# First weights and rows loaded and split in the phase before, decay rows stored by step, taps in two buffers

### Which function is being tuned?

```python
proj = jnp.einsum('bld,pd->blp', hidden_states, in_proj_w)   # hidden_states: normalised rows
gate = proj[..., :I]
hbc = proj[..., I:I + CONV_DIM]
dt = proj[..., -H:]
...
for k in range(K):                                           # K = 4 taps
    conv = conv + pad[:, k:k + L, :] * conv_weight[:, k]
xBC = jax.nn.silu(conv)
...
dt_p = jax.nn.softplus(dt + dt_bias)
A = -jnp.exp(A_log)
dA = jnp.exp(dt_p * A)                                       # the decay rows
def step(state, inp):
    dA_t, dtx_t, B_t, C_t = inp
    state = state * dA_t[..., None, None] + dtx_t[..., None] * B_t[:, :, None, :]
    y_t = jnp.einsum('bhpn,bhn->bhp', state, C_t)
...
yn = yn * jax.nn.silu(gate)
out = jnp.einsum('bli,di->bld', yn, out_proj_w)
```

### What does the change do?

The buffers of the first rows, weights, taps and the eight identity blocks, with their semaphores, move to a class `Ahead` that lives over both phases. Their loads are issued at the start of `step_phase`, and the six pieces of `wx` are split there. `dat` is stored as [group, step of 128 tokens, 8 heads x 128] by eight transfers, so that one slot's decay rows are one run of 4 KB. `cp` has one buffer for each half of a group's slots, loaded at slots 1 and 5 in place of slot 3. Cut to its core:

```diff
+class Ahead:
+    def __init__(self, nc, S, ctx):
+        def sb(n, s, d=F32):
+            return ctx.enter_context(nc.sbuf_tensor("m_" + n, s, d))
+        self.xn = sb("xn", [P, 2, KD, HT], F32R)
+        self.wx = sb("wx", [P, 2, XBC, KD * P], F32R)
+        self.sacc = sb("sacc", [P, SLOTS, DM])
+        self.cp = sb("cp", [P, 2, XBC, 5])
+        self.eye8 = sb("eye8", [P, HPG, P])
...
 # step_phase, SyncE
+            def load_xn(b):
+                for s in range(4 * b, 4 * b + 4):
+                    sp.dma_start(ahead.xn[:, :, :, s * P:(s + 1) * P].bitcast(F32),
+                                 xnt_dram[s].rearrange("p a (k t) -> p a k t", k=KD)).then_inc(ahead.xn_ld[b], 16)
             sp.dma_start(al[:], alog_dram.partition_broadcast(P)).then_inc(ld, 16)
             sp.dma_start(masks[:], S.masks_dram).then_inc(ld, 16)
+            sp.dma_start(ahead.sacc[:, 0:2, :], wx_dram[0, 0:2].rearrange("j p c -> p j c")).then_inc(ahead.first_ld[0], 16)
+            sp.dma_start(ahead.sacc[:, 2:XBC, :], wx_dram[0, 2:XBC].rearrange("j p c -> p j c")).then_inc(ahead.first_ld[1], 16)
+            load_xn(0)
+            for b in range(2):
+                sp.dma_start(ahead.cp[:, b, :, :], cp_dram[0]).then_inc(ahead.cp_ld[b], 16)
+            sp.dma_start(ahead.eye8[:], S.eye8_dram).then_inc(ahead.eye_ld, 16)
+            sp.dma_start(ahead.sacc[:, XBC:, :], wg_dram[0, :, 0:SLOTS - XBC, :]).then_inc(ahead.first_ld[2], 16)
+            load_xn(1)
             sp.wait_ge(dtc, 5)
-            sp.dma_start(dat_dram, dat[:].rearrange("h a t -> h (a t)")).then_inc(out, 16)
+            for g in range(GROUPS):
+                sp.dma_start(dat_dram[g].rearrange("a (h t) -> h a t", h=HPG), dat[g * HPG:(g + 1) * HPG, :, :]).then_inc(out, 16)
...
-            sp.wait_ge(out, 32)
+            sp.wait_ge(out, 16 * (GROUPS + 1))
+        @block.gpsimd
+        def _(pool):
+            pool.wait_ge(v, 11)
+            for j in range(XBC):
+                pool.wait_ge(ahead.w_hi, j + 1)
+                pool.tensor_tensor(ahead.wx[:, 1, j, :], ahead.sacc[:, j, :], ahead.wx[:, 0, j, :].bitcast(F32),
+                                   ALU.subtract).then_inc(ahead.w_lo, 1)
...
 # step_phase, ScalarE, after the activation that gives an
+            for j in range(XBC):
+                act.wait_ge(ahead.first_ld[0 if j < 2 else 1], 16)
+                act.activation(ahead.wx[:, 0, j, :], ahead.sacc[:, j, :], ACT.Copy).then_inc(ahead.w_hi, 1)
...
 # ssm_phase, SyncE
             def load_dab(hf, g, s):
-                sp.dma_start(dab[:, s % 2, :].rearrange("p (h t) -> p h t", h=HPG),
-                             dat_dram[bass.ds(g * HPG, HPG), bass.ds(hf * HT + s * P, P)].partition_broadcast(P))\
-                    .then_inc(dab_ld[s % 2], 16)
+                sp.dma_start(dab[:, s % 2, :], dat_dram[g, hf * SLOTS + s].partition_broadcast(P)).then_inc(dab_ld[s % 2], 16)
...
             def prologue():
-                sp.dma_start(sacc[:, 0:2, :], wx_dram[0, 0:2].rearrange("j p c -> p j c")).then_inc(first_ld[0], 16)
-                load_xn(0, 0)
-                sp.dma_start(sacc[:, 2:XBC, :], wx_dram[0, 2:XBC].rearrange("j p c -> p j c")).then_inc(first_ld[1], 16)
-                sp.dma_start(cp[:], cp_dram[0]).then_inc(cp_ld, 16)
-                sp.dma_start(eye8[:], S.eye8_dram).then_inc(eye_ld, 16)
-                sp.dma_start(sacc[:, XBC:FIRST, :], wg_dram[0, :, 0:FIRST - XBC, :]).then_inc(first_ld[2], 16)
...
                 load_dab(0, 0, 2)
-                load_xn(0, 1)
...
                 if kind != "last":
-                    if s == 3:
-                        plain_wait(sp, eye_ld, 16, ctap, 3 * XBC * (q + 2) + 1)
-                        sp.dma_start(cp[:], cp_dram[gn]).then_inc(cp_ld, 16)
+                    if s % 4 == 1:
+                        plain_wait(sp, eye_ld, 16, ctap, 3 * XBC * (q + 1) + 1)
+                        sp.dma_start(cp[:, s // 4, :, :], cp_dram[gn]).then_inc(cp_ld[s // 4], 16)
...
 # ssm_phase, GpSimd's prologue
-                for i in range(WP):
+                for i in range(XBC, WP):
                     low_piece(None, i)
...
 # ssm_phase, ScalarE's prologue
-                for i in range(XBC):
-                    high_piece(None, i)
-                act.wait_ge(cp_ld, 16)
+                act.wait_ge(cp_ld[0], 16)
```

More of the change, by code:

```diff
@@ L262, in _, with step_phase @@
             walk(pe, step, lambda n, i, k: project(n, k))
-def step_phase(nc, S, dtr, alog_dram, par_dram, dat_dram):
+class Ahead:
[7 more added lines that the diff above has]
+        self.eye8 = sb("eye8", [P, HPG, P])
+        self.eye_ld = S("m_eye_ld")
+        self.cp_ld = [S(f"m_cp_ld{i}") for i in range(2)]
+        self.xn_ld = [S(f"m_xn_ld{i}") for i in range(2)]
+        self.first_ld = [S(f"m_first_ld{i}") for i in range(3)]
+        self.w_hi, self.w_lo = S("m_w_hi"), S("m_w_lo")
+def step_phase(nc, S, dtr, alog_dram, par_dram, dat_dram, ahead, xnt_dram, wx_dram, wg_dram, cp_dram):
     with ExitStack() as ctx:
@@ L379, with ssm_phase @@
 X_SPLIT, G_SPLIT = {2: (0, 1), 3: (2, 3), 4: (4, 5)}, {5: (0, 1), 6: (2, 3)}
-def ssm_phase(nc, S, xnt_dram, wx_dram, wg_dram, ow_dram, cp_dram, d_dram, par_dram, dat_dram, s_dram, q_src, q_dst):
+def ssm_phase(nc, S, ahead, xnt_dram, wx_dram, wg_dram, ow_dram, cp_dram, d_dram, par_dram, dat_dram, s_dram, q_src, q_dst):
     with ExitStack() as ctx:
@@ L395, in sem @@
             return S("m_" + n)
-        xn = sb("xn", [P, 2, KD, HT], F32R)
-        wx = sb("wx", [P, 2, XBC, KD * P], F32R)
+        xn, wx, sacc, cp, eye8 = ahead.xn, ahead.wx, ahead.sacc, ahead.cp, ahead.eye8
+        eye_ld, cp_ld, xn_ld, first_ld, w_hi, w_lo = ahead.eye_ld, ahead.cp_ld, ahead.xn_ld, ahead.first_ld, ahead.w_hi, ahead.w_lo
         wg = sb("wg", [P, 2, KD, 512], F32R)
@@ L401, in ssm_phase @@
         raw = sb("raw", [P, 2, DM + 1])
-        cp = sb("cp", [P, XBC, 5])
         par = sb("par", [P, 2, 4, 4, HPG])
@@ L408, in ssm_phase @@
         dec = sb("dec", [P, 2, HPG * P])
-        eye8 = sb("eye8", [P, HPG, P])
         xs, dtx, xw, xd = (sb(n, [P, 2, 512]) for n in ("xs", "dtx", "xw", "xd"))
@@ L419, in ssm_phase @@
         half = sb("half", [P, 1])
-        sacc = sb("sacc", [P, SLOTS, DM])
         q_w, q_mask = (sb(n, [P, 2, QB, BLK]) for n in ("q_w", "q_mask"))
@@ L427, in ssm_phase @@
         p_gate, p_turn, p_bg, p_yi, p_ye, p_ou = (ps(n) for n in ("p_gate", "p_turn", "p_bg", "p_yi", "p_ye", "p_ou"))
-        eye_ld, cp_ld = sem("eye_ld"), sem("cp_ld")
-        xn_ld = [sem(f"xn_ld{i}") for i in range(2)]
         raw_ld = [sem(f"raw_ld{i}") for i in range(2)]
-        first_ld = [sem(f"first_ld{i}") for i in range(3)]
-        w_hi, w_lo, o_lo = sem("w_hi"), sem("w_lo"), sem("o_lo")
+        o_lo = sem("o_lo")
         par_ld = [sem(f"par_ld{i}") for i in range(2)]
@@ L705, in conv @@
                     dve.scalar_tensor_tensor(out=cv[:, b, j, d:SEQ], in0=p_in[j % 2][:, 0:SEQ - d],
-                                             scalar=cp[:, j, 3 - d:4 - d], in1=cv[:, b, j, d:SEQ],
+                                             scalar=cp[:, b, j, 3 - d:4 - d], in1=cv[:, b, j, d:SEQ],
                                              op0=ALU.mult, op1=ALU.add).then_inc(ctap, 1)
@@ L871, in evac @@
                 act.wait_ge(yi_done, free + 1)
-                act.activation(cv[:, b, j, :], p_in[j % 2][:], ACT.Identity, bias=cp[:, j, 4:5], scale=cp[:, j, 3:4])\
+                act.activation(cv[:, b, j, :], p_in[j % 2][:], ACT.Identity, bias=cp[:, b, j, 4:5], scale=cp[:, b, j, 3:4])\
                     .then_inc(cev, 1)
@@ L939, in extra @@
                         if what == "x":
-                            if s == 4:
-                                act.wait_ge(cp_ld, 16 * it + 32)
+                            if j == 0:
+                                act.wait_ge(cp_ld[1 - b], 16 * (it + b) + 16)
                             evac(q + 1, j, 1 - b, u)
@@ L1782, in program @@
         par = dram("par", [GROUPS, P, NT, 4, HPG])
-        dat = dram("dat", [HEADS, T])
+        dat = dram("dat", [GROUPS, NT, HPG * P])
+        stay = ctx.enter_context(ExitStack())
+        ahead = Ahead(nc, S, stay)
         with nc.sbuf_tensor("dtr", [P, NT, HEADS], F32) as dtr, S.reused():
             norm_phase(nc, S, ins["x"], xnt, "n0_", ins["wdt"], (ins["dt_bias"],), dtr)
-            step_phase(nc, S, dtr, ins["A_log"], par, dat)
+            step_phase(nc, S, dtr, ins["A_log"], par, dat, ahead, xnt, ins["wx"], ins["wg"], ins["cp"])
         x0 = ins["x"].rearrange("(a p) d -> a p d", p=P)
@@ L1790, in program @@
         dq_all = dram("dq", [QPIECES, P, QB * BLK])
-        ssm_phase(nc, S, xnt, ins["wx"], ins["wg"], ins["ow"], ins["cp"], ins["D"], par, dat, s0, ins["w123"], dq_all)
+        ssm_phase(nc, S, ahead, xnt, ins["wx"], ins["wg"], ins["ow"], ins["cp"], ins["D"], par, dat, s0, ins["w123"], dq_all)
+        stay.close()
         flat = dq_all.rearrange("n p k -> (n p k)")
```

### What did one profiled run look like?

One profiled execution on the slowest core, in us unless ns is written; L12 is line 12 of the kernel. 1 busy time (PEld: TensorE's weight loads), 2 busy tenths in 40 slices (PEclk: granted clock), 3 DMA queues, 4 the chain that ended last, 5 costly groups with the idle time before them and its releaser, 6 DMA issues. The chain is left out here.

```text
span 2803.3 us, 42139 instructions
## 1 busy us (share of the span) xinstructions
PE 2558.0 (91%) x12392; PEld 2037.3 (73%) x12392; DVE 2010.1 (72%) x2639; ACT 1410.8 (50%) x2379; POOL 1555.9 (56%) x1279
## 2 busy tenths in 40 slices
PE   6479999999999999999999999999978999999997
PEld 5257777777777777777777777777756888877775
DVE  5468888888888887888888888888863354454433
ACT  2246666666666666666666666566652221231211
POOL 1137786777877777687787878777660000140000
PEclk9889999999999999999999999999998999999999
DMA  5443433344353446444333333534215313332311
GB/s 183 130 94 76 82 77 81 66 84 75 67 81 81 84 68 144 93 69 80 81 84 67 74 78 65 97 68 82 64 47 160 106 56 106 99 99 90 90 39 54
DMA packets 276145, 239.56 MB, mean 85 GB/s; under 512 B 24592, under 2 KB 215184, under 8 KB 275872
## 3 DMA queue, kind: packets, MB, share of 16 engines
q1 hardware_dynamic: 274352, 232.97, 37.3%
q0 software_dynamic: 1712, 5.56, 0.7%
HBM read 196.67 MB, written 41.81 MB: 85 GB/s over the span
## 5 line engine op out<-in xcount | busy, mean ns | idle before, releaser
L652 POOL TENSOR_TENSOR m_q_acc<-m_q_acc,m_q_mask 128x576 f32<-128x576 f32 x448 | 654.0, 1460 | 376.1 <-ACT m_q_mask L910 332.1
L60 PE MATMUL m_p_in<-m_xn,m_wx 128*128 128x512 f32 x2304 | 565.9, 397 | 43.6 <-DMA m_xn<-xnt 23.2
L60 PEld LDWEIGHTS m_p_in<-m_xn,m_wx 128*128 128x128 f32 x2304 | 428.9, 190 | 139.7 <-DVE m_cv L705 23.6
L705 DVE SCALAR_TENSOR_TENSOR m_cv<-m_p_in,m_cp,m_cv 128x511 f32<-128x511 f32 (+2 forms) x576 | 426.2, 744 | 47.5 <-ACT m_cv L872 33.7
L60 PE MATMUL m_p_ou<-m_ow,m_yt 128*128 128x512 f32 x1536 | 402.7, 412 | 28.1 <-DVE m_ow L778 21.3
L60 PE MATMUL m_p_gate<-m_wg,m_xn 128*128 128x512 f32 x1536 | 377.4, 395 | 0.7 <-ACT m_sg L884 0.7
L905 ACT ACTIVATE m_q_mask<-m_q_w 128x576 f32<-128x576 f32 x448 | 303.1, 677 | 140.0 <-POOL m_q_acc L652 86.7
L60 PEld LDWEIGHTS m_p_ou<-m_ow,m_yt 128*128 128x128 f32 x1536 | 289.3, 195 | 92.6 <-DVE m_ow L778 21.0
L714 DVE TENSOR_TENSOR_SCAN m_dec<-m_dab,m_eye 128x1024 f32<-128x1024 f32 x128 | 340.6, 2661 | 0.2 <-DMA m_dab<-dat 0.2
L1064 PEld LDWEIGHTS m_p_yi<-m_dtx,m_dec 128*128 128x128 f32 x2048 | 245.6, 193 | 122.3 <-DVE m_dec L730 77.8
L60 PEld LDWEIGHTS m_p_gate<-m_wg,m_xn 128*128 128x128 f32 x1536 | 286.3, 189 | 60.2 <-ACT m_sg L884 1.1
(11 more groups left out here) (193 smaller groups left out, 3812.7 us busy)
## 6 DMA issues: line engine op xcount, KB each, us to landing
m_dab<-dat SPq DMA_DIRECT2D x128, 512.0 KB, 14.6
m_raw<-in_wx_dram SPq DMA_DIRECT2D x90, 256.0 KB, 5.9
m_raw<-in_ow_dram SPq DMA_DIRECT2D x64, 256.5 KB, 8.2
t_xn<-xnt SPq DMA_DIRECT2D x32, 512.0 KB, 6.4
m_raw<-in_wg_dram SPq DMA_DIRECT2D x62, 256.0 KB, 3.7
m_q_w<-in_w_dram SPq DMA_DIRECT2D x32, 288.0 KB, 6.9
dq<-m_q_res SPq DMA_DIRECT2D x32, 288.0 KB, 6.2
xnt<-n_xh SPq DMA_DIRECT2D x16, 512.0 KB, 2.9
```

Source lines behind the costliest of these rows:

```text
L60: last = pe.matmul(out, stat(a, k), mov(b, k), start=(n == 0), stop=(n == 3 * kt - 1))
L652: pool.tensor_tensor(q_acc[:], q_acc[:], q_mask[:, j % 2, :, :], ALU.subtract).then_inc(q_add, 1)
L705: dve.scalar_tensor_tensor(out=cv[:, b, j, d:SEQ], in0=p_in[j % 2][:, 0:SEQ - d], scalar=cp[:, j, 3 - d:4 - d], in1=cv[:, b, j, d:SEQ], op ...
```

### What were the times without the change?

| what | before |
| --- | --- |
| time, median of 3 | 2807.58 us |
| profiled execution: time, span | 2805.15 us, 2803.3 us |
| TensorE busy | 2558.0 us (91%) |
| VectorE busy | 2010.1 us (72%) |
| ScalarE busy | 1410.8 us (50%) |
| GpSimd busy | 1555.9 us (56%) |
| DMA | 239.56 MB in 276145 packets, 215184 of them from 512 B to under 2 KB |
| TensorE busy from 109 to 170 us | 31.77 of 61.00 us |
| TensorE busy from 300 to 1000 us | 662.59 of 700.00 us |

### What was expected?

It took TensorE's waits for data, at the recurrent stage's opening and for output weights in the loop (VectorE's chain close behind), as the cost: 2807.6 - 20 - 10 = 2778 us, range 2764 to 2791.

### What happened to the run time?

Change in run time: -1.1%.

The changed kernel took 2777.1 us (median of four, 2775.64 to 2779.5) beside 2808.18 us (2807.02 to 2810.29) for the kernel before. The ratio is 0.9889, 95% interval 0.9872 to 0.9906, so about 31 us less; the interval spans gains of 26 to 36 us. The profiled execution's span is 2774.0 us in place of 2803.3.

What follows compares the result with a forecast made beforehand.

Steps and rivals of the forecast that it cites:

- First product from 119.5 to 113 us, 6.5 us gained: Opening of the recurrent stage: with loads and splits moved into the step-size phase, TensorE starts near 113, not 119.5 us.
- The 13.57 us idle before slot 0 disappear: Opening: rows loaded ahead are there by then, removing TensorE's 13.57 us idle; with the earlier start about 20 us.
- Eight stores push the parameters' store back by 4 us: End of the step-size phase: eight issues in place of one, at 0.58 us each, delay the parameters' store about 4 us.
- Half of TensorE's 21.3 us for the output weights comes back in the loop: Steady loop: faster decay rows let output weights come sooner; half of TensorE's 21.3 us wait, 10 us, is gained.
- the second term: Steady loop: the 10 us counted from TensorE's 21.3 us wait for split output weights.
- Two tap buffers hide nothing: Tap loads in the recurrent stage: taps in two buffers hide nothing that shows as a wait; no gain counted.
- The slower side: Stores delayed by loads ahead; tap loads delay weights 2 us in 16 groups: 32 more, 20 less, 2820 us; slower 0.03.

### Why was the prediction right, and where its steps were wrong?

The time was forecast as 2778 us and came out at 2777.1. The gain has two causes of about the same size, and they overlap. The decay rows, fetched as eight 512 B pieces by each of 128 partitions, took 14.6 us for 512 KB and kept the transfers behind them waiting; TensorE paid for that where fresh rows and weights were due, with 13.57 us of idle time before slot 0 and about 3.3 us at the change of halves. And the first rows and weights were loaded only once the recurrent stage had begun, so that it could not start when its parameters were stored. With only the layout of the decay rows changed the kernel took 2791.07 us, with only the loads ahead (and two tap buffers) 2788.28, beside 2805.16 before: 14.1 and 16.9 us, and 28.5 with both parts (and one tap buffer). That the sum came within 1 us is partly luck: one of its two terms failed, and other things made up for it.

- **First product from 119.5 to 113 us, 6.5 us gained.** Right: 113.53 us, 6.0 us. With the loads ahead and one store for all decay rows, in their old layout, the first product came at 110.3 us.
- **The 13.57 us idle before slot 0 disappear.** Right in size (19.7 us at slot 0, 6.0 of them from the start), incomplete in cause. The prediction gave it all to loading the rows ahead. With only the layout of the decay rows changed, and the rows still issued after the first scan, 1.44 us of the idle time was left. The two parts overlap here: either removes this wait. With the loads ahead and the old layout, slot 0 started 26.1 us early, but by slot 2 7.2 us were lost again, in waits for decay rows and for output weights behind them. Neither part alone is the gain.
- **Eight stores push the parameters' store back by 4 us.** Right for the issue, 4.85 us; the phase itself ended 3.6 us later. How much of that reaches the time stays open: a kernel with the same runs of decay rows and one store took 2772.69 us, 4.0 us less than one with eight stores (and one tap buffer) on the same chip, but its first product came only 0.4 us earlier than there, and most of its lead built up after slot 0, where its products took TensorE 10 us less of busy time.
- **Half of TensorE's 21.3 us for the output weights comes back in the loop.** This step failed. The transfer did come earlier, the 57.2 us of waiting for it fell to 0.4 us, and TensorE still waited 21.3 us. The transfer's delay had been hidden: ScalarE now waits 31.9 us for TensorE at the same place, where it had waited 8.5, and the last word before TensorE is still VectorE's low part of these weights. VectorE had hardly waited for these weights before (0.5 us); it comes to them in its own fixed order of work. A wait that ends in a transfer was taken for one that TensorE's wait follows from.
- **In its place** the faster decay rows gave about 3.3 us once, at the change of halves. There SyncE's loads of rows took 6.75 us to issue in place of 17.87, and the gate weights behind them came in time. The slot there took 13.35 us with the full change, 16.68 with the loads ahead and the old layout, and 17.75 before; the 1.1 us between the last two is the clock, since the same twelve products took 3.05 and 4.59 us. About 1.8 us more came between slots 0 and 2, where TensorE no longer came out of idle time at 1.2 GHz (granted clock at slot 0: 0.50 before the change, 1.00 with it). Together with the 1.1 that is 6.2 us and not 10.
- **Why the sum still met the time.** The spans of the two profiled executions differ by 29.3 us. At the last slot the lead is 26.4 us; the other 2.8 us lie after it, where nothing was changed and five other kernels took 721.2 to 721.5 us. The medians differ by 31.1 us, with an interval from 26 to 36, which is wider than the 4 us by which the second term was off.
- **Two tap buffers hide nothing.** Nothing speaks against it: with one buffer the time was 0.9894 of that before (0.9878 to 0.9911), with two 0.9889 (0.9872 to 0.9906). An effect of a few microseconds would not show.
- **The slower side**, with SyncE's queue held up by more tap loads and by the loads ahead, did not come. No row showed the 2 us for each group that it was added up from. The loads ahead were all issued by 89.7 us, 8 us before the first store.

The Trainium skill, "DMA: Bandwidth & Descriptors", section "Queues, rings and completion order", says that each DMA engine takes descriptors from a ring in order. The traces here fit that: four loads of rows took 18.67 us to issue behind old decay rows and 6.47 us behind new ones. Starting a transfer earlier and shortening the one ahead of it are then two ways to the same place.

What stays open: why the repeated short reads are slow, what eight stores cost, and why TensorE's granted clock differed between executions in places that the changes do not touch. With the layout alone 3.8 us were won between slots 63 and 127 that the full change did not show; they are no wait, since the same work kept TensorE busy 893.27 us there, 899.34 with the full change and 897.71 before.

### What carries over to other kernels?

Look for a transfer that no engine waits for but that is slow for its bytes (here 512 KB in 14.6 us): in an ordered queue its price is paid by what stands behind it, at the places where fresh data are due, not where it is used. When a wait ends in a transfer, follow the chain on to the engine that bounds the kernel before its time is counted; if another engine's fixed order stands between, the wait only moves. Two parts of one change that remove the same wait have to be run one by one, since the trace of both together credits whichever one thinks of first.

### What did the runs show of the hardware that was not expected?

Short packets alone were not what made the decay rows slow, and the DMA engines were not busy all the time while they came. The view of transfers of the kernel before, 130 to 145 us, where the old decay rows are in the queue:

```profile
DMA packets 1672, 0.91 MB, mean 61 GB/s; under 512 B 111, under 2 KB 1613, under 8 KB 1671
```

And of the changed kernel, 69 to 97 us, where weights and normalised rows are loaded ahead:

```profile
DMA packets 9984, 7.14 MB, mean 255 GB/s; under 512 B 640, under 2 KB 8832, under 8 KB 9984
```

Both move mostly packets from 512 B to under 2 KB, one at 61 GB/s and the other at 255. The DMA engines were busy 45% of the first stretch and 92% of the second. What differs in the program is that all 128 partitions read the same eight pieces of decay rows. As one 4 KB run, still read by 128 partitions, the 512 KB land in 3.8 us. Why the repeated short reads are slow no run here shows.

The Trainium skill, "DMA: Bandwidth & Descriptors", section "Specifications", gives 512 B as the least transfer for line rate. The loads at 255 GB/s do not speak against it; the broadcast of 512 B pieces does not fit it. By an estimate from its size and its time to landing (512 KB in 14.6 us) that came at about 36 GB/s.
